# The last four batches of a graph layer with routed attention: another order of work, and the output of batch 30 turned on TensorE

**Profiler page.** One profiled execution on the slowest core, in us unless ns is written; L12 is line 12 of the kernel. 1 busy time (PEld: TensorE's weight loads), 2 busy tenths in 40 slices (PEclk: granted clock), 3 DMA queues, 4 the chain that ended last, 5 costly groups with the idle time before them and its releaser, 6 DMA issues.

```text
span 974.0 us, 26794 instructions
## 1 busy us (share of the span) xinstructions
PE 936.6 (96%) x10000; PEld 653.6 (67%) x10000; DVE 795.7 (82%) x1922; ACT 583.1 (60%) x1732; POOL 516.9 (53%) x651
## 2 busy tenths in 40 slices
PE   8988889999999999999999999999999999999985
PEld 3646557766676777767677776766777667677752
DVE  6887988888888888888888888888888888887883
ACT  2254666555666655566675555667655566765572
POOL 1145345555555565555556565555555555556553
PEclk9989999999999999999999999999999999999998
DMA  8443359797665667756666776666677666667673
GB/s 305 149 108 96 74 135 160 157 174 139 147 127 141 159 151 173 153 140 136 132 152 152 170 167 137 136 131 151 153 159 172 140 142 129 141 150 142 115 129 52
DMA packets 307370, 140.68 MB, mean 144 GB/s; under 512 B 270848, under 2 KB 279040, under 8 KB 307328
## 3 DMA queue, kind: packets, MB, share of 16 engines
q1 hardware_dynamic: 297024, 113.84, 53.5%
q0 software_dynamic: 9728, 25.24, 11.4%
q10 hardware_dynamic: 576, 1.05, 0.3%
HBM read 32.80 MB, written 42.01 MB: 77 GB/s over the span
## 4 chain that ended last, share of the span: by engine, by line
PE 82%; issue 2%; ACT 1%; DVE 1%; DMA 1%; POOL 1%; SPq 0%; POOLq 0%; DVEq 0%
PE bank L1279 76%; PE bank L1376 2%; PE bank L1340 2%; PE bank L1342 1%; PE bank L1415 1%; DMA o_t<-o_s 1%; ACT w_raw L694 0%; POOL xn_s_lo L594 0%; SPq L395 0%; DMA e_t<-e_s 0%; DMA w_raw<-o_s 0%; DVE z_junk L1187 0%; POOLq L37 0%; ACT e L694 0%; POOL route L516 0%
## 5 line engine op out<-in xcount | busy, mean ns | idle before, releaser
L694 ACT ACTIVATE e<-bank,s_bias,unscale 128x128 f32<-128x128 f32 x480 | 215.0, 498 | 46.5 <-DVE s_bias L1006 46.5
L526 POOL TENSOR_TENSOR e_s<-e,e_s 128x512 f16<-128x512 f32 x120 | 157.3, 1330 | 34.8 <-DVE xn L960 34.6
L1279 PE MATMUL bank<-sel_t,w_hi 128*128 128x128 f16 x1920 | 146.4, 219 | 0.0
L1279 PEld LDWEIGHTS bank<-sel_t,w_hi 128*128 128x128 f16 x1920 | 118.5, 98 | 6.9
L694 ACT ACTIVATION_READ_ACCUMULATOR e<-bank,s_bias,unscale 128x1 f32 x480 | 117.5, 245 | 0.0
L594 POOL TENSOR_TENSOR xn_s_lo<-xn,xn_s_hi 128x512 f16<-128x512 f32 x62 | 70.2, 1149 | 83.3 <-DVE alpha_lo L893 78.5
L653 ACT ACTIVATE q_t_hi<-bank 128x512 f16<-128x512 f32 x32 | 19.1, 596 | 149.9 <-PE bank L1279 149.9
L1279 PE MATMUL bank<-sel_t,w_lo 128*128 128x128 f16 x960 | 92.8, 219 | 0.0
L495 POOL TENSOR_TENSOR var_eps<-moments,eps 128x2 f32<-128x2 f32 x64 | 13.6, 212 | 139.8 <-DVE moments L955 139.6
L516 POOL DMA_INDIRECT route<-routed_row,rank_row x64 | 64.9, 1013 | 39.3 <-issue 39.3
L1002 DVE TENSOR_REDUCE s_max<-bank 128x4 f32<-128x512 f32 x122 | 83.4, 683 | 0.0
(11 more groups left out here) (181 smaller groups left out, 2297.2 us busy)
## 6 DMA issues: line engine op xcount, KB each, us to landing
x_in<-in_x SPq DMA_DIRECT2D x32, 512.0 KB, 4.7
out<-x_mid SPq DMA_DIRECT2D x32, 512.0 KB, 3.5
adj_in<-in_adj_t SPq DMA_DIRECT2D x32, 256.0 KB, 2.7
e_t<-e_s SPq DMA_TRANSPOSE x120
w_raw<-in_gnn_wq_t SPq DMA_DIRECT2D x4, 256.0 KB, 4.8
w_raw<-in_gnn_wk_t ACTq DMA_DIRECT2D x4, 256.0 KB, 4.9
w_raw<-in_gnn_w SPq DMA_DIRECT2D x1, 1024.0 KB, 9.5
w_raw<-in_wq SPq DMA_DIRECT2D x1, 1024.0 KB, 11.7
```

The source lines that it names most:

```text
L526: pool.tensor_tensor(e_s[1][:, i, :], e[:, i, :, :].rearrange("p k n -> p (k n)"), e_s[0][:, i, :], ALU.subtract).then_inc(e_lo_ready, 1)
L694: last = act.activation(e[:, i, j, :], ps_scores[i][:, j * P:j * P + P], ACT.Exp, bias=s_bias[:, h:h + 1], scale=unscale_scores, accum_out ...
L1279: last = pe.matmul(dst, lhs(l, k), rhs(r, k), start=(n == 0 and k == 0), stop=(n == 2 and k == steps - 1))
```

**Starting point.**

| what | value |
|---|---|
| time, median of 3 runs | 976.58 us (975.35 to 976.87) |
| profiled execution: its time | 975.8 us |
| its span | 974.0 us |
| busy: PE, DVE, ACT, POOL | 936.6, 795.7, 583.1, 516.9 us |
| chain that ended last, by engine | PE 82%, issue 2%, ACT 1%, DVE 1%, DMA 1%, POOL 1% |
| granted clock of PE, 937 to 949, 949 to 959, 959 to 968 us | 0.86, 0.98, 0.83 of full |
| PE busy in 926 to 937, 949 to 959, 959 to 968 us | 6.89 of 11, 5.86 of 10, 7.32 of 9 us |

**Computes.**

```python
x = x + _L0_gnn_ref(_layernorm(x), adj, L0_gnn_weight, L0_gnn_wq, L0_gnn_wk)
x = x + _L0_ffn_ref(_layernorm(x), L0_ffn_Wg, L0_ffn_Wq, L0_ffn_Wk, L0_ffn_Wv, L0_ffn_Wo)

def _L0_ffn_ref(token_inputs, Wg, Wq, Wk, Wv, Wo):
    B, N, D = token_inputs.shape
    C = int(N * 0.5)
    gate = jax.nn.sigmoid((token_inputs @ Wg)[..., 0])
    _, idx = jax.lax.top_k(gate, C)
    attn_in = jnp.take_along_axis(token_inputs, idx[..., None], axis=1)
    q = (attn_in @ Wq).reshape(B, C, H, dh)
    k = (attn_in @ Wk).reshape(B, C, H, dh)
    v = (attn_in @ Wv).reshape(B, C, H, dh)
    scores = jnp.einsum('bqhd,bkhd->bhqk', q, k) / jnp.sqrt(jnp.float32(dh))
    attn = jax.nn.softmax(scores, axis=-1)
    o = jnp.einsum('bhqk,bkhd->bqhd', attn, v).reshape(B, C, D) @ Wo
    gate_sel = jnp.take_along_axis(gate, idx, axis=1)
    out = jnp.zeros_like(token_inputs)
    return out.at[jnp.arange(B)[:, None], idx].set(o * gate_sel[..., None])
```

**Patch.** In the tail alone the order of work on all engines is changed. The maxima of scores of batches 30 and 31 go ahead of the sums and splits on DVE; the values of batch 30 are multiplied after the keys of batch 31, before its scores; the output of batch 30 is turned on TensorE as that of 31 was; batches 30 and 31 have gates and row numbers of their own, and 31 a gated tile. In the last period the logit rows go ahead of the projection. Cut to its core:

```diff
+        gated_drain = gated + [gated[0], w_raw[:, 3, 3 * DIM:4 * DIM]]
-        ps_v_drain = [None, B[0], B[0], B[1]]
-        ps_proj_drain = [B[1], B[0], B[1], S[1]]
+        ps_v_drain = [None, B[0], B[1], B[1]]
+        ps_proj_drain = [B[0], B[0], S[2], S[1]]
+        ps_ot_drain = [None, None, B[1], S[0]]
...
@@ SP
-            load_picked(d2, d2 % 2)
-            turn_o(d2, o_t_last_both)
...
@@ POOL
+            number_rows(d2, 3, 2)
             e_low(d2, 2, e_drain[2], e_s_drain)
             e_low(d2, 3, e_drain[2], e_s_drain)
+            pool.wait_ge(o_lo_ready, d0 + 1)
+            pool.wait_ge(o_rec_ready, d1 + 1)
+            outputs_normalised(d1, o_rec_drain[1])
             output_low(d1)
-            add_rows(d0)
+            add_rows(d0, d0 % 2, gated_drain[0])
+            number_rows(d3, 2, 3)
             pool.wait_ge(o_lo_ready, d1 + 1)
+            pool.wait_ge(o_rec_ready, d2 + 1)
             outputs_normalised(d2, o_rec_drain[2])
-            output_low(d2)
-            number_rows(d2, d2 % 2)
-            add_rows(d1)
-            number_rows(d3, 2)
-            add_rows(d2)
-            add_rows(d3)
+            add_rows(d1, d1 % 2, gated_drain[1])
+            add_rows(d2, 2, gated_drain[2])
+            add_rows(d3, 3, gated_drain[3])
...
@@ ACT
+            def turned_output_high(n):
+                act.wait_ge(ot_psum, n - 1)
+                act.activation(o_t_drain[n][0][:, :, :].rearrange("p k n -> p (k n)"), ps_ot_drain[n][:, :], ACT.Copy)\
+                    .then_inc(ot_hi_ready, 1)
...
             transposed_high(2)
             transposed_high(3)
-            act.wait_ge(o_t_loaded, d2 * 16)
-            output_high(d2)
-            gated_projection(d1, d1 % 2, d1 // 2, ps_proj_drain[1])
...
+            turned_output_high(2)
             act.wait_ge(o_sum_ready, d2 * 2 + 2)
             attention_cross(d3)
...
+            gated_projection(d1, d1 % 2, d1 // 2, ps_proj_drain[1])
+            turned_output_high(3)
+            gated_projection(d2, 2, 0, ps_proj_drain[2], gated=gated_drain)
+            gated_projection(d3, 3, 0, ps_proj_drain[3], gated=gated_drain)
@@ DVE
             attention_sum(d0)
-            shifted_sums(d1, 1)
-            values_split(d1, ps_v_drain[1])
             for i in range(2):
                 score_bounds(d2, i)
-            for i in (2, 3):
-                shifted_scores(d2, i, d0 * GROUPS + GROUPS, e_drain[2])
+            values_split(d1, ps_v_drain[1])
+            shifted_scores(d2, 2, d0 * GROUPS + GROUPS, e_drain[2])
             head_low(q_t, ps_q_drain[3], d3, q_hi_ready, q_lo_ready)
+            shifted_scores(d2, 3, d0 * GROUPS + GROUPS, e_drain[2])
             head_low(k_t, ps_k_drain[3], d3, k_hi_ready, k_lo_ready)
+            values_split(d2, ps_v_drain[2], v_drain[2])
+            for i in range(2):
+                score_bounds(d3, i)
             dve.wait_ge(o_norm_ready, d0 * 2 + 2)
             attention_sum(d1)
-            for i in range(2):
-                score_bounds(d3, i)
+            shifted_sums(d1, 1)
+            output_gate(d1, d1 % 2)
             for i in (2, 3):
                 shifted_scores(d3, i, d1 * GROUPS + i + 1)
             shifted_sums(d2, 2, e_drain[2])
-            values_split(d2, ps_v_drain[2], v_drain[2])
-            dve.wait_ge(gated_ready, d0)
-            output_gate(d1, d1 % 2)
             values_split(d3, ps_v_drain[3], v_drain[3])
+            output_gate(d2, 2)
             dve.wait_ge(o_norm_ready, d1 * 2 + 2)
             attention_sum(d2)
             for i in range(GROUPS):
-                low(e_t[1][:, i, :, :].rearrange("p k n -> p (k n)"), ps_et[i][:, :],
-                    e_t[0][:, i, :, :].rearrange("p k n -> p (k n)"), et_hi_ready, i + 1, et_lo_ready)
+                transposed_low(i)
+            output_gate(d3, 3)
             shifted_sums(d3, 3)
-            dve.wait_ge(gated_ready, d1)
-            output_gate(d2, d2 % 2)
+            turned_output_low(2)
             dve.wait_ge(o_norm_ready, d2 * 2 + 2)
             attention_sum(d3)
...
@@ PE
+            def transpose_output(n):
+                for i in range(2):
+                    pe.wait_ge(o_norm_ready, (d0 + n) * 2 + i + 1)
+                    for k in (2 * i, 2 * i + 1):
+                        last = pe.transpose(ps_ot_drain[n][:, k * P:k * P + P],
+                                            o_norm[:, 4 * k:4 * k + 4, :].rearrange("p h d -> p (h d)"), ident[:, :])
+                last.then_inc(ot_psum, 1)
+
+            def project_turned(n):
+                pe.wait_ge(ot_hi_ready, n - 1)
+                project(ps_proj_drain[n], range(2), o_t_drain[n])
+                pe.wait_ge(ot_lo_ready, n - 1)
+                project(ps_proj_drain[n], (2,), o_t_drain[n]).then_inc(proj_psum, 1)
...
-                    project(ps_proj, range(2))
-                    logit_rows(g)
-                    project(ps_proj, (2,)).then_inc(proj_psum, 1)
+                    if last(t):
+                        logit_rows(g)
+                        project(ps_proj).then_inc(proj_psum, 1)
...
             picked_product(4, ps_k_drain[3], sel_t[3], k_psum)
+            pe.wait_ge(q_lo_ready, d3 + 1)
+            values(ps_v_drain[2], sel_t[2])
             pe.wait_ge(e_ready, d2 * GROUPS + 2)
             pe.wait_ge(e_shift_ready, 4)
             head_scores(d3)
@@ -1531,35 +1554,24 @@
             attention_output(d1)
             pe.wait_ge(o_t_loaded, d0 * 16 + 16)
             project(ps_proj_drain[0]).then_inc(proj_psum, 1)
-            values(ps_v_drain[2], sel_t[2])
-            pe.wait_ge(gated_ready, d0 + 1)
+            pe.wait_ge(v_lo_ready, d2 + 1)
             values(ps_v_drain[3], sel_t[3])
             pe.wait_ge(o_sum_ready, d1 * 2 + 2)
             attention_output(d2, e_t_drain, v_drain[2], e_t_drain_loaded)
-            transpose_exponentials(0)
-            transpose_exponentials(1)
+            for i in range(GROUPS):
+                transpose_exponentials(i)
+            pe.wait_ge(v_lo_ready, d3 + 1)
+            transpose_output(2)
+            pe.wait_ge(o_sum_ready, d2 * 2 + 2)
+            for i in range(GROUPS - 1):
+                attend_group(i)
+            attend_group(GROUPS - 1).then_inc(o_psum, 2)
             pe.wait_ge(o_t_loaded, d1 * 16 + 16)
+            pe.wait_ge(gated_ready, d0 + 1)
             project(ps_proj_drain[1]).then_inc(proj_psum, 1)
...
+            transpose_output(3)
+            project_turned(2)
+            project_turned(3)
```

More of the change, by code:

```diff
@@ L107, in gnn_then_routed_attention @@
         gate = sb("gate", [P, 1])
-        gate_out = [sb(f"gate_out{i}", [P, 1]) for i in range(2)]
-        picked = [sb(f"picked{i}", [P, 2]) for i in range(3)]
+        gate_out = [sb(f"gate_out{i}", [P, 1]) for i in range(4)]
+        picked = [sb(f"picked{i}", [P, 2]) for i in range(4)]
         picked_z = [p[:, 0:1] for p in picked]
@@ L113, in gnn_then_routed_attention @@
         batch_rows = sb("batch_rows", [P, 1], i32)
-        picked_row = [sb(f"picked_row{i}", [P, 1], i32) for i in range(2)]
+        picked_row = [sb(f"picked_row{i}", [P, 1], i32) for i in range(4)]
         cmp_junk = sb("cmp_junk", [P, TC, TOKENS], fp16)
@@ L152, in gnn_then_routed_attention @@
         o_t = [o_t_both[:, p, :, :] for p in range(2)]
-        o_t_last_both = w_raw[:, 3, 0:DIM].bitcast(fp16).rearrange("p (s k n) -> p s k n", s=2, k=KC)
-        o_t_last = [o_t_last_both[:, p, :, :] for p in range(2)]
+        o_t_drain_both = w_raw[:, 3, 0:DIM].bitcast(fp16).rearrange("p (s k n) -> p s k n", s=2, k=KC)
+        o_t_drain = [o_t, o_t, [o_t_drain_both[:, p, :, :] for p in range(2)], o_t]
         gated = [sb(f"gated{i}", [P, DIM]) for i in range(2)]
+        gated_drain = gated + [gated[0], w_raw[:, 3, 3 * DIM:4 * DIM]]
         banks = [ctx.enter_context(nc.psum_tensor(f"bank{i}", [P, DIM], fp32)) for i in range(8)]
@@ L171, in gnn_then_routed_attention @@
         ps_et = S
-        ps_ot = S[0]
         ps_q_drain = [None, None, B[0], B[1]]
         ps_k_drain = [None, None, B[1], B[0]]
-        ps_v_drain = [None, B[0], B[0], B[1]]
-        ps_proj_drain = [B[1], B[0], B[1], S[1]]
+        ps_v_drain = [None, B[0], B[1], B[1]]
+        ps_proj_drain = [B[0], B[0], S[2], S[1]]
+        ps_ot_drain = [None, None, B[1], S[0]]
         ps_bound = [B[2], B[2], S[2], S[3]]
@@ L249, in gnn_then_routed_attention @@
         sel_t_loaded = [sem(f"sel_t_loaded{i}") for i in range(4)]
-        picked_loaded = [sem(f"picked_loaded{i}") for i in range(3)]
+        picked_loaded = [sem(f"picked_loaded{i}") for i in range(4)]
         q_psum = sem("q_psum")
@@ L396, in turn_e, with turn_o @@
                                        e_s_both[:, i, :, :].rearrange("p s n -> p (s n)")).then_inc(loaded, 16)
-            def turn_o(b, o_t_both=o_t_both):
+            def turn_o(b):
                 sp.wait_ge(o_hi_ready, b + 1)
@@ L458, in _ @@
             load_picked(d1, d1 % 2)
```

(148 more changed lines are left out.)

**Effect.** The edit hardly moved the run time (-0.34%).

The time went from 976.24 us to 973.13 us (medians of 20 runs each; ratio 0.9966, 95% interval 0.9957 to 0.9976): 3.1 us less, where 972.4 us with a range of 970.2 to 974.6 had been forecast.

A forecast was written before the change was run, and what follows sets the result against it. The tail was taken as bound by a chain across engines, with DVE holding after both TensorE waits go; output of 31, transposes and two projections end 3 to 5 us sooner, taken as 4.2, giving 972.4 us (970.2 to 974.6).

The forecast's parts named there:

- Values of 30 in the wait before the scores of 31: Tail, TensorE: maxima first bring exponentials about 2 us sooner; values (2.78 us) fit the 2.73 us wait, about 2.7 us ahead.
- The 3.66 us wait goes because the output no longer takes the DMA: Tail, before the projection of 30: the 3.66 us wait goes, as its output skips split and DMA.
- VectorE then holds, and the output of 31 is normalised at about 956.2 and not 958.46, so 2.3 us earlier: Tail: DVE, with nearly unbroken work from the scores of 31, holds until its normalised output ends, about 956.2, before 958.46.
- The last two projections, 2.78 us each, 4.12 if the first meets a lowered clock: Tail end, TensorE: projections of 30 and 31 back to back, 2.78 us each; 4.12 if the first meets a lowered clock.
- The sum: Output of 31, transposes (0.45 us) and two projections end at about 962 to 964, not 967.3; gain 3 to 5 us.
- The strongest way to the other side: Tail: delayed sums of 29 stall TensorE before attention of 31, projections at lowered clock; about 978 us; slower: 0.05.

**Why the prediction was right, and which steps of it missed.**

The main cause of the measured 3.1 us (976.24 to 973.13 us) is that TensorE stood idle 2.77 us less in the tail, which here runs from the last period's second normalisation on VectorE to the end: 6.79 us and not 9.56. Its two waits, 2.73 us before the scores of batch 31 and 3.66 us before the projection of batch 30, went away with some smaller ones, and 5.51 us came back as two new waits: 2.30 us before the attention of batch 30, and 3.21 us for GpSimd to normalise the output of 30. Before, the end hung on the DMA with the output of 30, after which TensorE had 8.0 us to go; after, it hangs on GpSimd's normalised output of 30, which releases TensorE 5.8 us earlier, with 10.9 us of unbroken work to go.

Each of the two parts of the change takes the gain alone: with only the output of 30 turned on TensorE the kernel took 971.62 us, with only the new order 971.40 us (before, on that chip, 976.03 us). The tail, 62.39 us before and 59.53 us with both, was 58.95 and 58.81 us with one of them. They work on the same stretch and do not add up.

- **Values of 30 in the wait before the scores of 31.** Said: maxima first, values inside the wait, about 2.7 us ahead. This held, and a little more came of it: the exponentials of 30 began 3.1 us sooner, where about 2 had been put. Counted from the start of the tail the scores start at 25.08 us (before 25.75), with the values, 2.7 us of work, already behind them, so TensorE is about 3.3 us ahead. It did not keep all of that: after the 2.30 us wait it began the attention of 30 only 2.26 us ahead of before.
- **The 3.66 us wait goes because the output no longer takes the DMA.** The wait went, but the turn on TensorE is not needed for it. With the turn alone, in the old order, 0.43 us of it were left; with the new order and the DMA put back, TensorE waited for the DMA 0.52 us, and the time was 971.40 us.
- **VectorE then holds, and the output of 31 is normalised at about 956.2 and not 958.46, so 2.3 us earlier.** This is the step that failed, in its size and in its path. It came 0.54 us earlier (45.56 us into the tail, 46.10 before), and 1.16 us in a second trace of the same kernel. And VectorE did not hold the end: it was done with that output at 956.18 us, and TensorE reached its transposes at 956.83 us, straight from the projection of 29, unbroken since GpSimd had released it at 951.73. The path from the output of 30 through TensorE's own list was not in the sum.

  Without the turn the output of 31 came 2.29 us earlier (43.81), the size that had been put, but there VectorE does not have the split of the output of 30 that the forecast counts in.

  With the turn, TensorE's list has the transposes of 30 ahead of the attention of 31, and they waited for GpSimd, which drained behind the scatter of batch 28 for 5.02 us before it normalised the output of 30. With the row numbers that contain this drain moved behind that output, the kernel took 970.30 us, with a tail of 57.43 us, and the output of 31 came 2.02 us earlier than before (44.08): about 1.5 to 2.1 us of the gain had gone there. The drain alone does not delay the output of 31: the new order without the turn has one of 4.94 us at the same place, but no transposes of 30 in front of the attention of 31. A smaller piece, 0.44 us by the start of the sum of output 30 (38.24 us into the tail, 37.80 without the turn), had arisen on VectorE itself, where small scalings took longer beside GpSimd's work; in the second trace (37.56) it was not there.
- **The last two projections, 2.78 us each, 4.12 if the first meets a lowered clock.** They took 5.19 us together, at full clock. The lowered clock (0.50 of full from 952 to 954 us) fell on the transposes of 30 and the attention of 31 ahead of them.
- **The sum.** The end of the projections was put at 962 to 964 against 967.3 before. It came at 962.62, which is 964.4 on the clock of the trace of before (the tail began 1.74 us earlier): a gain of 2.9, just under the 3 to 5, as the step on VectorE was missed by 1.7 us and the projections were shorter by 0.4 us than two at 2.78. That it came so near is in part luck: the sum runs through the output of 31 on VectorE, which did not hold the end, and TensorE came free only 0.65 us after that output was ready.
- **The strongest way to the other side** had TensorE stall for the normalised output of 30 ahead of the attention of 31. That stall came, 3.21 us, but the projections ran at full clock. It was laid to the sums of batch 29. With the drain moved the stall was still 2.30 us, and the chain then ran through VectorE's list with those sums in it; the drain came on top, as GpSimd began the output of 30 at 2.86 us after the start of its sum, and at 0.60 us with the drain moved. The stall took back a part of the gain, and not all.

The logit rows, which the sum left out, are worth nothing that was measured: with them put back the kernel took 973.56 us.

What stays open is how much of the drain's cost comes only from the place of the transposes in TensorE's list: with them behind the attention of 31 the tail was 58.25 us, against 58.88 and 59.53 us of the whole change, too near to their spread to say.

**What to carry to other kernels.**

When a trace shows two waits one behind the other, ask of each cure what it does alone: here either one gave the whole gain, and both together no more. Before work is moved ahead in an engine's list, read for every wait that this puts in front of other work which engine ends it, and what that engine's own list has ahead of it, drains and scatters included. Compare tails from a mark that no version touches: the loop ahead of it differed here by 1.74 us between the two traces compared, more than half of the effect, and by 6.6 us in another.

**What the hardware showed that had not been expected.**

A drain on GpSimd right at an indirect scatter lasted here about as long as the scatter took to land: 4.94 to 5.12 us in the five traces with the drain in that place, behind a scatter whose kind took 4.8 us from issue to landing (median of its issues in the tail), and 1.61 us where the scatter had been issued some 3 us earlier. That the drain waits for the landing is concluded from these times.

A scaling of 128 x 4 fp32 values on VectorE, 0.23 us at its shortest, took 0.98 us twice in the tail after. The first of them ended at 938.09, and GpSimd's subtraction of 128 x 512 values had started at 936.91 and ended at 938.07:

```profile
936.91 1.16 POOL L524 TENSOR_TENSOR w_raw<-w_raw 128x512 f16<-128x512 f32 x1
```

The same was there before the change, in one scaling that ended at 932.15 beside a subtraction that ended at 932.12:

```profile
931.22 0.93 DVE L1006 TENSOR_SCALAR s_bias<-s_max,unscale 128x4 f32<-128x4 f32 x1
...
930.97 1.15 POOL L539 TENSOR_TENSOR o_s<-o_norm,o_s 128x512 f16<-128x512 f32 x1
```

Over 0.23 us each, the four scalings of batches 30 and 31 took 0.95 us more before, 1.78 us after and 0.81 us in the second trace, so the new order lengthened VectorE's list by this in one trace and not in the other. The Trainium skill, "SBUF — State Buffer", section "SBUF: two separate sides", says that VectorE in some modes and GpSimd share a port pair as an exclusive lock, held for a whole instruction. The trace agrees with that in the 0.98 us, which end with GpSimd's instruction; whether this scaling runs in such a mode no run here shows.
